# Wavelet mix and spectral mix of 64 channels: three tiles for the modes' result, stored in two transfers a chunk, eight x buffers, and the Gram copies on ScalarE

**Trace summary.** How to read it: one execution, slowest core, us unless ns; L and a number is a source line. 1 busy time by engine, 2 the same in 40 slices (tenths; PEclk the granted TensorE clock), 3 DMA queues, 4 the chain that set the end, 5 groups by cost and what they waited for, 6 DMA issues and landing times.

```text
span 1487.7 us, 46663 instructions
## 1 busy us (share of the span) xinstructions
PE 1331.7 (90%) x21266; PEld 1021.0 (69%) x21266; DVE 1175.3 (79%) x1484; ACT 482.0 (32%) x784; POOL 348.7 (23%) x158
## 2 busy tenths in 40 slices
PE   3789999999999999987349999999998989999997
PEld 2567676767676776766347777777777767777765
DVE  7999999999999999952127778677776767677876
ACT  0124353535252535331012333233322222232322
POOL 0000000000000000101014444344444334344443
PEclk9989999999999999998669999999999999999999
DMA  6565656566655656589948999999999899899997
GB/s 255 230 223 228 242 224 223 208 229 228 232 220 215 221 225 242 204 304 372 386 153 335 405 397 383 381 403 404 402 391 400 323 377 354 354 358 396 407 400 322
DMA packets 71861, 455.88 MB, mean 306 GB/s; under 512 B 8816, under 2 KB 16112, under 8 KB 20464
## 3 DMA queue, kind: packets, MB, share of 16 engines
q1 hardware_dynamic: 66352, 443.84, 76.6%
q10 hardware_dynamic: 5312, 9.06, 2.0%
HBM read 310.78 MB, written 142.08 MB: 304 GB/s over the span
## 4 chain that ended last, share of the span: by engine, by line
PE 46%; DVE 36%; DMA 11%; issue 3%; ACT 1%; ACTq 1%; SPq 0%; POOL 0%; DVEq 0%; POOLq 0%
PE ps_o L797 25%; DVE lh L497 16%; DVE t L490 15%; PE ps_o L813 8%; DMA xr<-x 7%; PE ps_gram L623 4%; DMA f_scr<-fo 3%; PE ps_h L784 3%; DVE ot L585 3%; PE ps_x L675 2%; PE ps_x L664 1%; PE ps_aw L637 1%; ACTq L884 1%; PE ps_x L654 1%; PE ps_f L766 1%
## 5 line engine op out<-in xcount | busy, mean ns | idle before, releaser
L797 PE MATMUL ps_o<-lohi,wlh 128*128 128x256 f32 x2048 | 491.7, 393 | 17.0 <-DVE ot L585 9.5
L585 DVE SCALAR_TENSOR_TENSOR ot<-ps_o,bias,hi 128x256 f32<-128x256 f32 (+1 forms) x768 | 380.8, 565 | 130.6 <-ACT hi L906 130.3
L797 PEld LDWEIGHTS ps_o<-lohi,wlh 128*128 128x128 f32 x2048 | 385.5, 194 | 107.9 <-issue 43.8
L386 POOL TENSOR_TENSOR lohi<-xr 128x1024 f32<-128x1024 f32 x128 | 303.5, 2371 | 494.9 <-DVE lohi L575 494.9
L623 PEld LDWEIGHTS ps_gram<-lh 128*64 128x64 f32 x8192 | 259.3, 141 | 108.7 <-DVE lh L497 61.9
L906 ACT ACTIVATE hi<-ps_o,bias 128x256 f32<-128x256 f32 (+1 forms) x384 | 182.2, 545 | 466.7 <-PE ps_o L813 466.7
L623 PE MATMUL ps_gram<-lh 128*64 128x65 f32 x8192 | 277.1, 227 | 61.4 <-DVE lh L497 58.2
L490 DVE TENSOR_TENSOR t<-lh 128x2048 f32<-128x2048 f32 x128 | 287.2, 2284 | 11.7 <-DMA lh<-xt 10.0
L497 DVE TENSOR_TENSOR lh<-t 128x2048 f32<-128x2048 f32 x128 | 287.8, 2291 | 6.5
L575 DVE TENSOR_TENSOR lohi<-xr 128x1024 f32<-128x1024 f32 x128 | 156.1, 1219 | 46.6 <-DMA xr<-x 46.4
L355 POOL TENSOR_TENSOR rstd<-var,table 128x1 f32<-128x1 f32 x16 | 37.1, 2317 | 614.3 <-DVE var L415 614.3
(11 more groups left out here) (72 smaller groups left out, 373.1 us busy)
## 6 DMA issues: line engine op xcount, KB each, us to landing
lh<-xt SPq DMA_DIRECT2D x128, 1024.0 KB, 6.8
xr<-x SPq DMA_DIRECT2D x128, 1024.0 KB, 9.9
out<-ot SPq DMA_DIRECT2D x128, 1024.0 KB, 7.7
lh<-weights SPq DMA_DIRECT2D x16, 2048.0 KB, 17.9
f<-f_scr ACTq DMA_DIRECT2D x32, 128.0 KB, 4.3
f_scr<-fo ACTq DMA_DIRECT2D x60, 64.0 KB, 10.9
spec_scr<-spec SPq DMA_DIRECT2D x7, 512.0 KB, 4.8
sq<-spec_scr SPq DMA_DIRECT2D x16, 224.0 KB, 12.6
```

Of the source, the lines that this page charges most:

```text
L386: pool.tensor_tensor(lohi[n % LOHI][:, 1, :, :], v[:, :, 0, :], v[:, :, 1, :], ALU.subtract).then_inc(hi_ready, 1)
L585: ins = dve.scalar_tensor_tensor(ot[n % OUT][:, r, j, :], ps_o[p % PAIRS][:, at, 0, :], bias3[:, 0, b:b + 1], hi[p % 2][:, at, :], ALU.add ...
L797: ins = pe.matmul(ps_o[p % PAIRS][:, 2 * bank:2 * bank + 2, s, :], wlh3[:, b, s, :], lohi[n % LOHI][:, s, 4 * h + 2 * bank:4 * h + 2 * ban ...
```

**Starting point.**

| | us |
|---|---|
| median of 3 runs | 1492.35 |
| lowest, highest | 1484.52, 1493.81 |
| the profiled execution | 1489.49 |
| its span | 1487.7 |

**Computes.**

```python
x = x + _L0_conv_ref(_gn(x), w_LL, b_LL, w_LH, b_LH, w_HL, b_HL, w_HH, b_HH)
x = x + _L1_conv_ref(_gn(x), weights1, weights2)        # x: (8, 64, 256, 256) float32

def _gn(v, G=32, eps=1e-5):          # group norm, 2 channels a group
    g = v.reshape(B_, G, C_ // G, H_, W_)
    return ((g - mean) / sqrt(var + eps)).reshape(v.shape)

def _L0_conv_ref(...):               # Haar wavelet of one level, four 64x64 mixes, back
    Lw, Hw = _dwt_axis(x, -1)
    LL, LH = _dwt_axis(Lw, -2)
    HL, HH = _dwt_axis(Hw, -2)
    LL, LH, HL, HH = _mix(LL, w_LL, b_LL), ...     # einsum('oc,bchw->bohw') + b
    return _idwt_axis(_idwt_axis(LL, LH, -2, H), _idwt_axis(HL, HH, -2, H), -1, W)

def _L1_conv_ref(x, weights1, weights2):           # weights: (64, 64, 32, 32)
    x_dct = _dct1_2d(x)
    low = einsum("bixy,ioxy->boxy", x_dct[:, :, :32, :32], weights1)
    high = einsum("bixy,ioxy->boxy", x_dct[:, :, -32:, :32], weights2)
    out_ft = zeros; out_ft[:, :, :32, :32] = low; out_ft[:, :, H-32:, :32] = high
    return _dct1_2d(pad(out_ft))
```

**Modification.**

`fo` gets a third tile (`FO = 3`), and the spectrum's `sq` goes from four tiles to three. `f_scr` is laid out with the mode's row ahead, so that each chunk is stored in two transfers instead of eight, and each image of it is loaded in one instead of four; the table "ch" is reordered to match. The x buffers go from five to eight (`XRAW`); the first loads of x wait until the last weights have landed, the load of f comes between them, and in the loop the load stands ahead of the store. In the first stage ScalarE copies the Gram matrices from PSUM into `gb`, and a copy of biases is made once instead of once an image.

```diff
--- before.py
+++ after.py
@@ -28,9 +28,10 @@
 RAW, HAT = 4, 4
 TURNS, WAVES, MIXES = 16, 8, 2
 ROUNDS = TURNS + WAVES + MIXES
-SQ = 4
+SQ, FO = 3, 3
+SLOT_PAIRS = SLOTS // 2
 PAIR_OF = (1, 0, 3, 2)
-XRAW, LOHI, OUT, PAIRS, HW = 5, 3, 3, 3, 4
+XRAW, LOHI, OUT, PAIRS, HW = 8, 3, 3, 3, 4
 PARTS = ((slice(0, 2), slice(0, 2)), (slice(2, 4), slice(2, 4)), (slice(4, 8), slice(0, 4)))
 
 TABLE = {}
@@ -71,7 +72,7 @@
     put("dw", pair[:, :MODES].transpose(2, 0, 1))
     put("dh", pair.transpose(2, 0, 1))
     put("half", 0.5 * np.eye(P))
-    rows8 = inverse.reshape(K2, CHUNKS, 4, 2, 2).transpose(0, 2, 1, 3, 4)
+    rows8 = inverse.reshape(2, MODES, CHUNKS, 4, 2, 2).transpose(1, 0, 3, 2, 4, 5)
     put("ch", np.tile(rows8.reshape(K2, -1), (2, 1)))
     even, odd = inverse[:MODES, 0::2], inverse[:MODES, 1::2]
     cw = np.stack([(even + odd) / 2, (even - odd) / 2], axis=1)
@@ -88,7 +89,7 @@
 
 def build(nc, xt, x, mix_t, biases, weights, constants, out):
     spec_scr = nc.dram_tensor("spec_scr", (QUADS, 2, C, B, 4 * MODES), F32, kind="Internal").ap()
-    f_scr = nc.dram_tensor("f_scr", (2, B, MODES, 2, MODES, MODES), F32, kind="Internal").ap()
+    f_scr = nc.dram_tensor("f_scr", (MODES, 2, B, 2, MODES, MODES), F32, kind="Internal").ap()
     with ExitStack() as ctx:
         def sem(name):
             return ctx.enter_context(nc.semaphore(name))
@@ -143,17 +144,19 @@
             second, bank = placed(stack)
             second("weights_in", [P, SLOTS * SLOT + 128])
             wq = lh[:, 0:SLOTS * SLOT].rearrange("p (s k l o) -> p s k l o", s=SLOTS, k=HALF, l=4)
-            sq = [None, None] + [second(f"sq{i}", [P, 2, B, 4 * MODES]) for i in (2, 3)]
+            sq, fo = [None] * SQ, [None] * FO
+            sq[2] = second("sq2", [P, 2, B, 4 * MODES])
+            fo[2] = second("fo2", [P, 2, 2, HALF, MODES])
             sq[0:2] = [second(f"sq{i}", [P, 2, B, 4 * MODES]) for i in (0, 1)]
             second("spec_last", [P, MODES, MODES])
-            fo = [second(f"fo{i}", [P, 2, 2, HALF, MODES]) for i in range(2)]
+            fo[0:2] = [second(f"fo{i}", [P, 2, 2, HALF, MODES]) for i in range(2)]
             ps_f = [bank(f"ps_f{i}", [P, 2, 2, 4, MODES]) for i in range(8)]
         with ExitStack() as stack:
             third, bank = placed(stack)
-            lohi = [third(f"lohi{i}", [P, 2, CHUNK, WP]) for i in range(LOHI)]
-            xr = [None] * 4 + [third("xr4", [P, CHUNK, 2, WP])]
+            xr = [None] * 4 + [third(f"xr{i}", [P, CHUNK, 2, WP]) for i in range(4, XRAW)]
             xr[0:4] = [third(f"xr{i}", [P, CHUNK, 2, WP]) for i in range(4)]
             gw = [third(f"gw{i}", [P, MODES, 2, C]) for i in range(2)]
+            lohi = [third(f"lohi{i}", [P, 2, CHUNK, WP]) for i in range(LOHI)]
             f = [third(f"f{i}", [P, MODES, MODES]) for i in range(2)]
             ot = [third(f"ot{i}", [P, CHUNK, 2, WP]) for i in range(OUT)]
             hi = [third(f"hi{i}", [P, 4, WP]) for i in range(2)]
@@ -184,6 +187,7 @@
         mats_ready = sem("mats_ready")
         gram_done = sem("gram_done")
         gram_read = sem("gram_read")
+        gram_copied = sem("gram_copied")
         aw_done = sem("aw_done")
         aw_read = sem("aw_read")
         x_done = sem("x_done")
@@ -214,7 +218,7 @@
         modes_done = sem("modes_done")
         f_act_read = sem("f_act_read")
         f_dve_read = sem("f_dve_read")
-        f_stored = [sem(f"f_stored{i}") for i in range(2)]
+        f_stored = [sem(f"f_stored{i}") for i in range(FO)]
 
         x_loaded = [sem(f"x_loaded{i}") for i in range(XRAW)]
         lo_ready = sem("lo_ready")
@@ -229,13 +233,13 @@
         combined = sem("combined")
         stored = [sem(f"stored{i}") for i in range(OUT)]
 
-        def stored_modes(chunk, g, second):
-            return (f_scr[:, :, 4 * chunk + g, :, HALF * second:HALF * second + HALF, :]
-                    .rearrange("h b p l o -> (h b) p (l o)"),
-                    fo[chunk % 2][32 * g + second:32 * g + 32:2, second, :, :, :].rearrange("p c l o -> p c (l o)"))
+        def stored_modes(chunk, second):
+            return (f_scr[4 * chunk:4 * chunk + 4, :, :, :, HALF * second:HALF * second + HALF, :]
+                    .rearrange("g h b p l o -> (g h b) p (l o)"),
+                    fo[chunk % FO][second:P:2, second, :, :, :].rearrange("p c l o -> p c (l o)"))
 
         def emptied_modes(chunk, bank):
-            return (fo[chunk % 2][:, :, :, 4 * bank:4 * bank + 4, :],
+            return (fo[chunk % FO][:, :, :, 4 * bank:4 * bank + 4, :],
                     ps_f[4 * (chunk % 2) + bank][:, :, :, :, :])
 
         def h_bank(b, w, p):
@@ -305,15 +309,16 @@
             for slot in (4, 5):
                 spectral_weights(slot)
             sp.wait_ge(x_done, ROUNDS * B)
-            for chunk in (2, 3):
-                load_modes(chunk)
+            load_modes(2)
 
             for chunk in range(SQ, QUADS):
                 sp.wait_ge(modes_done, 4 * (chunk - SQ) + 4)
                 load_modes(chunk)
-                for slot in (2 * PAIR_OF[chunk % SQ], 2 * PAIR_OF[chunk % SQ] + 1):
-                    sp.dma_start(lh[:, slot * SLOT:(slot + 1) * SLOT], weights[2 * chunk + slot % 2, :, :])\
-                      .then_inc(w_in[slot], 16)
+                if chunk + 1 < QUADS:
+                    pair = PAIR_OF[(chunk + 1) % SLOT_PAIRS]
+                    for slot in (2 * pair, 2 * pair + 1):
+                        sp.dma_start(lh[:, slot * SLOT:(slot + 1) * SLOT], weights[2 * chunk + 2 + slot % 2, :, :])\
+                          .then_inc(w_in[slot], 16)
 
             def load_x(n):
                 if n >= XRAW:
@@ -322,25 +327,36 @@
                 sp.dma_start(xr[n % XRAW][:, :, :, :].rearrange("p r a w -> p (r a w)"), x[n, :, :])\
                   .then_inc(x_loaded[n % XRAW], 16)
 
+            def load_f(b):
+                sp.dma_start(f[b % 2][:, :, :].rearrange("p l o -> p (l o)"),
+                             f_scr[:, :, b, :, :, :].rearrange("k h p l o -> p (k h) (l o)")).then_inc(f_in[b % 2], 16)
+
             def store(n):
                 sp.wait_ge(combined, 3 * n + 3)
                 sp.dma_start(out[n, :, :], ot[n % OUT][:, :, :, :].rearrange("p r a w -> p (r a w)"))\
                   .then_inc(stored[n % OUT], 16)
 
+            last = 2 * PAIR_OF[(QUADS - 1) % SLOT_PAIRS]
+            for slot in (last, last + 1):
+                sp.wait_ge(w_in[slot], 32)
             sp.wait_ge(modes_done, 4 * 5)
-            for n in range(4):
+            for n in range(2):
                 load_x(n)
-            sp.wait_ge(modes_done, 4 * 6)
-            load_x(4)
             sp.wait_ge(f_act_read, 2 * QUADS)
             sp.wait_ge(f_dve_read, 2 * QUADS)
-            for g in (2, 3):
-                for second in range(2):
-                    sp.dma_start(*stored_modes(QUADS - 1, g, second)).then_inc(f_stored[1], 16)
+            sp.dma_start(*stored_modes(QUADS - 1, 1)).then_inc(f_stored[(QUADS - 1) % FO], 16)
+            load_x(2)
+            for i in range(FO):
+                sp.wait_ge(f_stored[i], 32 * len(range(i, QUADS, FO)))
+            load_f(0)
+            for n in range(3, XRAW):
+                load_x(n)
+            load_f(1)
+            load_x(XRAW)
             for n in range(STEPS):
+                if n + 1 + XRAW < STEPS:
+                    load_x(n + 1 + XRAW)
                 store(n)
-                if n + XRAW < STEPS:
-                    load_x(n + XRAW)
             for i in range(OUT):
                 sp.wait_ge(stored[i], 16 * len(range(i, STEPS, OUT)))
 
@@ -378,8 +394,7 @@
             power1(B - 1)
             pool.wait_ge(pow1_done, B)
             pool.wait_ge(x_done, ROUNDS * B)
-            for i in (2, 3):
-                clear(i)
+            clear(2)
             for n in range(STEPS):
                 pool.wait_ge(lo_ready, n + 1)
                 v = xr[n % XRAW]
@@ -397,11 +412,7 @@
 
             def gram_moments(b):
                 g = ps_gram[b % 2][:, 0:2 * (C + 1)].rearrange("p (s c) -> p s c", c=C + 1)
-                dve.wait_ge(gram_done, b + 1)
-                for i in range(2):
-                    part = slice(C * i, C * i + C)
-                    dve.tensor_copy(gb[part, :, C * i:C * i + C], g[part, :, 0:C])
-                    dve.tensor_copy(gb[part, :, P + i:P + i + 1], g[part, :, C:C + 1])
+                dve.wait_ge(gram_copied, b + 1)
                 step(dve.tensor_tensor(diag[:, :, :], g[:, :, 0:C],
                                        tab("diag").rearrange("p (s c) -> p s c", c=C), ALU.mult))
                 dve.tensor_tensor(vec0[:, 0:1], g[:, 0, C:C + 1], tab("msum"), ALU.mult).then_inc(gram_read, 1)
@@ -433,7 +444,6 @@
             def moments_x1(b):
                 dve.wait_ge(e_done, b + 1)
                 step(dve.tensor_copy(mus[0:C, 5:6], ps_tiny[0:C, mu_cols + 5:mu_cols + 6]))
-                dve.tensor_copy(bt[0:C, 1:4], braw[0:C, 1:4])
```

(53 more changed lines are left out.)

**Forecast.** It took VectorE to bound the first stage, DMA and the mode stores the second, TensorE, close to what DMA can feed, the third. Gains of 4 + 7 + 6 = 17 us gave 1475 us, range 1458 to 1490.

**Effect.** New time over old: 1.0306, so slower.

| | before | changed |
|---|---|---|
| median, us | 1489.51 (4 runs) | 1528.99 (4 runs) |
| lowest, highest | 1484.52, 1493.81 | 1526.31, 1538.9 |
| span of the profiled execution | 1487.7 | 1524.5 |

The changed kernel is slower: the ratio is 1.0306, with an interval from 1.0267 to 1.0345. The forecast was 1475 us.

A forecast was written before the change was run, and what follows sets the result against it.

The forecast's parts named there:

- The step that failed: End of the second stage: f arrives 3 us behind one more x, near 757 us instead of 764.3 us.
- The rival that looked right: Third stage: eight loads ahead of stores make VectorE wait for output tiles; 25 us, leaving 1500 us; slower overall given 0.06.
- First stage: To about 640 us, VectorE tightest: Gram copies leave it, 6 us for seven images, 4 us counted as gained.
- Second stage: 674 to 764 us: three tiles and two issues instead of eight remove waits for mode stores; 7 us gained.
- Third stage: After the second stage: eight x buffers take away the loads' latency, not the bandwidth limit; 6 us counted as gained.

**Why the prediction was wrong.**

**The main cause.** The change made the time longer, by 2.7% to 3.5%, because of how it reads back f, the modes of one image (512 KB, eight images): in one transfer whose outermost dimension has two entries, and that runs on about two of the sixteen DMA engines. In the kernel before with only this load changed, one load of f had the DMA engines to itself: it took 10 us at 52 GB/s and kept 12.7% of them busy, and two of sixteen are 12.5%. When the same bytes went as 128 rows, the engines together moved over 400 GB/s. With f read as 128 rows and the rest of the change in place the kernel took 1473.78 us instead of 1528.99 us, 55 us less; with only this load put into the kernel before, that one took 1531.43 us instead of 1486.74 us, 45 us more. In both the rows of the scratch tensor were reordered too, but with that order left as in the change and the load cut into two transfers of 64 rows the time was 1476.53 us. That it is exactly two engines is inferred from share and rate, as the trace has no row by engine.

The Trainium skill, "DMA: Bandwidth & Descriptors", section "Why a DMA increments its semaphore by 16 and not by 1", states the rule: the number of engines is the largest number up to 16 that divides the sizes of the outermost dimensions (other than 1) on both sides, here 2 of the source and 128 rows of the tile. By that rule it is 2 engines for this load, and 16 for 64 or 128 rows; the traces agree, with 52 GB/s for this load alone, and over 400 GB/s with 128 rows.

**Why 512 KB cost so much.** An estimate: two engines carry 256 KB each, which at the 27 GB/s an engine that the full rate of 430 GB/s gives is 9.8 us (10 us were measured); spread over sixteen it would be 1.2 us. So each load of f puts the two engines some 8.6 us behind. The 1 MB loads and stores run at the full rate, over all engines, and land with the last of them: behind the first loads of f the engines moved 66 GB/s or less for over 7 us, nearly all of it 8 KB packets of loads of x. Six loads fall into the third stage: 6 x 8.6 = 52 us at most. The third stage was measured at 745.2 us against 698.7 us with f in 128 rows, 46.5 us. Nearly all of the estimate comes through there, and a likely reason is that the DMA has little slack in which two engines could catch up: with f in 128 rows its mean busy share from 800 to 1480 us is 94%. But how much comes through isn't fixed: with five x buffers it was 39.1 us (736.7 against 697.6 us), in the kernel before 31.8 us (739.8 against 708.0 us). No run separates what sets this share.

Which wait shows the delay follows the order in the loop: with the load ahead of the store it is VectorE's wait for its output tiles (107.5 us, and 94.6 us with five buffers), with the store ahead of the load its wait for x (129.0 us, with five buffers).

**The step that failed.** The forecast said that f would be there 3 us behind one more load of x, at 757 us. It took the one transfer that replaces four as the same bytes at the same rate, and had no term for how the new pattern spreads over the DMA engines. At the end of the second stage f took 19.2 us from issue to landing instead, and TensorE started on it at 764.8 us. And the six loads in the third stage weren't in the sum at all, as before they were on no path: the forecast made that stage 6 us shorter than 708.0 us, and it became 37 us longer, 745.2 us.

**The rival that looked right.** The forecast's strongest way to a slower time was that eight loads in flight stand ahead of the stores, so that VectorE waits for output tiles. The symptom came exactly: stores land after 12.5 us instead of 7.7 us, and VectorE waits 107.5 us for them. The mechanism is another. With five x buffers the stores still landed after 12.5 us and the time was 1516.69 us (one run); with eight buffers and f spread well they landed after 7.5 us. So a transfer's late landing need not mean that too much stood ahead of it in its queue; some of its engines may be late. The depth may still add to it: that run was 12 us under the median with eight buffers, while with f in two transfers of 64 rows the two depths agree (1475.52 and 1476.53 us).

**First stage: right in kind, somewhat more than said.** The forecast gave 4 us for the Gram copies on ScalarE. The modes start at 667.9 us instead of 674.5 us, 6.6 us earlier; in the three kernels with f spread well it is 669.1 to 670.1 us, 4.4 to 5.4 us earlier. Of this 0.8 us comes after the first stage's last matmuls began (from there to the modes it was 7.0 us, and is 6.3 us now), where the change has one tile of the spectrum less to clear and fill. No run takes the Gram copies alone, so that they gave the rest is argued. The copies themselves cost ScalarE as much as they had cost VectorE (minimum, median, maximum in ns, from the tile's instructions in the changed kernel, which answer to rows of 292 and 154 ns before):

```profile
L887 ACT ACTIVATE gb<-ps_gram x16: 259/266/282, 92.9 to 635.2; 64x128 f32<-64x128 f32 x16
L888 ACT ACTIVATE gb<-ps_gram x16: 157/160/162, 93.1 to 635.4; 64x2 f32<-64x2 f32 x16
```

**Second stage: the stores went off the path as said, and the gain was given back.** The forecast had f ready 7 us earlier, at 757 us. With f in 128 rows TensorE starts on it at 750.5 us, 14 us earlier than before; with f in two transfers at 757.3 us. Up to its load of f the latter has the changed kernel's code, and yet its last chunk starts 71.9 us after the modes instead of 67.5 us, so some 4 us of this stage may be spread from one execution to the next. But the third stage starts at 773.0 us in the one and 780.9 us in the other, against 779.7 us before. The transform of f takes 22.5 us instead of 15.3 us, since TensorE stands idle about 4 us ahead of each of its last three rounds, where it was 1.6 to 1.8 us before. From the timeline of the kernel with f in 128 rows:

```profile
750.49 2.09 PE L795 MATMUL ps_h<-kept,f 64*32 64x64 f32 x123 [2.92 <-DMA f<-f_scr]
...
757.21 1.82 PE L795 MATMUL ps_o<-kept,f 64*32 64x64 f32 x107 [4.29 <-issue]
...
763.42 1.82 PE L795 MATMUL ps_h<-kept,f 64*32 64x64 f32 x107 [4.06 <-issue]
...
769.64 1.94 PE L795 MATMUL ps_o<-kept,f 64*32 64x64 f32 x110 [4.06 <-issue]
```

The DMA is full with the x loads issued behind f until 768 us, where before it was almost idle. One packet of the DMA queue for instructions falls into each of these three idle times, and none into those of the kernel before, so TensorE may have been waiting for its next instructions behind the loads of x. No run separates this, so it is argued only.

**Third stage: the gain is there, but not from the buffers.** The forecast gave 6 us to eight x buffers. With f spread well the stage is 696.4 to 698.7 us long against 708.0 us, 9 to 12 us less, and it is as short with five buffers in use (697.6 us). VectorE's waits for x, 46.4 us before, are gone in both.

So the sum of 1475 us is about what the change brings with f in 64 or 128 rows (1476.53 and 1473.78 us), but that is in part luck. By the spans of the kernel with 128 rows the three stages gave 5.4, 1.3 and 9.3 us, where the forecast had 4, 7 and 6 us: the second stage gave next to nothing, and the third more than said. The term that was missing, the width of the load of f, is about four times the whole gain (55 us against the 14.6 us from 1488.33 to 1473.78 us).

**What to carry to other kernels.**

When transfers are merged, read the outermost dimension on both sides of the new pattern, not only the bytes and the runs: a leading dimension of 2 put 512 KB on about two of sixteen engines and cost 55 us (1528.99 against 1473.78 us), and laying the scratch tensor out so that the rows merge into one dimension of 128 cost nothing. A small narrow transfer delayed the wide ones behind it (stores landed after 12.5 us instead of 7.5 us, median), so look for it not only in its own row but in the landing times of the others, the longest too: with the store ahead of the load the median hardly moved (8.1 us against 7.7 us), but the longest was 16.6 us instead of 10.1 us. Its mark is a stretch in which the DMA is a tenth busy while transfers are in flight. Where the DMA was 94% busy, most of such a delay wasn't made up.

**What the runs showed of the hardware that I had not expected.**

- 512 KB on about two engines delay 1 MB stores that use all of them: the longest landing of a store was 21.6 us in the changed kernel, and 10.1 us before.
- The delay crosses queues: ScalarE issues six of the eight loads of f, and the stores of SyncE's queue land late behind them. The Trainium skill, "DMA: Bandwidth & Descriptors", section "Issuing engines are not separate DMA queues", says that transfers of all issuing engines run on the same 16 DMA engines; the store waits behind ScalarE's load at 880 us agree.
- TensorE's idle time put down to issue, between rounds of 128 small matmuls, was 4.1 to 4.3 us where it began with the DMA at 380 to 437 GB/s, and 1.6 to 1.8 us with it almost idle. In the kernel with two transfers of 64 rows and five buffers it was 5.12 and 4.05 us where it began with the DMA busy, and 1.31 us ahead of the last round, when it had run empty. In the changed kernel it was 1.07, 1.58 and 1.86 us, the last with the DMA busy again but no packet of instructions in it.
